# Adding the halves of three gate weights: GpSimd additions replaced by accumulating DMAs

## The chip, the cores and the metric

The kernel runs on the 8 cores of one Trainium2 chip. Each core takes 2 of the 16 rows of the batch and works alone on them. The metric is the device time in microseconds (us) of the slowest core.

## The reference, cut to what matters

```python
h = relu(layernorm(x)); x = x + (einsum('nm,bmd->bnd', adj, h) @ weight + bias)
h = relu(layernorm(x))
for _ in range(3):
    a = einsum('nm,bmd->bnd', adj, h)          # in_mat and out_mat are both adj
    av = concatenate([a, a], axis=-1)
    z = sigmoid(av @ w3.T + b3 + h @ u3.T + bu3)
    r = sigmoid(av @ w4.T + b4 + h @ u3.T + bu3)
    hv = tanh(av @ w5.T + b5 + (r * h) @ u5.T + bu5)
    h = (1 - z) * h + z * hv
x = x + h
```

x is 16 rows of 512 nodes by 256 features, adj is 512 x 512, and w3, w4, w5 are 256 x 512 each. Since both halves of av are the same array, av @ w.T equals a @ (w_left + w_right).T. So the kernel needs, for each of the three gates, the sum of two 256 x 256 halves, 256 KB each.

## The kernel before, in words

Every fp32 matmul is made of three fp32r products: each operand is split into a high part (ScalarE writes it) and a rest (VectorE or GpSimd subtracts), and high x high, rest x high and high x rest are summed in PSUM. The batch rows are s = 0 and 1. The first layer mixes nodes (`mix(0, ...)`, `mix(1, ...)`, L398), projects (`project`, L422) and adds the residual (`residual`, L784); the second norm then gives `xn` (`norm_row`, L762), `nat_hi` (ScalarE, L602) and `nat_lo` (VectorE, `norm_rest`, L771). The gated layer follows in six slots c = 0 to 5, rows in turn: TensorE mixes the state (L398), multiplies the state by U3, the mixed state by W4, W3 and W5, and the reset state by U5 (L407 to L409).

The order on each engine is written out by hand, and each engine takes its instructions in order. A step that waits holds up what stands behind it.

- SyncE issues all loads at the start, in the order x, adj, W0, x, bias, U3, then `gate_raw` for W4, W3, W5 (L257: both halves, 512 KB each), then U5 and the biases. Later it moves 32 x 32 squares of the state between partitions.
- GpSimd's list (L335 to L362) mixes `inverse_std` (L315, which VectorE's norms wait for), `adj_rest` (L320), `add_bias` (L333), `weight_rest` (L223: `w_lo` = `w_sum` - `w_hi`) and `gate_sum` (L326: `w_sum` = one half + other half). After it come four DMA issues at L366 and sixteen at L378.
- ScalarE's `split_weight(w)` (L587) waits for `w_sum_ready[w]` and writes `w_hi`. W4 is split ahead of the slots, W3 between the two `split_mixed` of slot 0, W5 and U5 ahead of slot 0's reset sigmoid (L647).
- VectorE computes `nat_lo` for row 1 of the first norm with L749, for row 0 of the second norm with L771; both read two arrays in SBUF.

GpSimd's list around the change:

```python
            add_bias(0, 1)
            gate_sum(W4, 1)
            inverse_std(2, 0)
            inverse_std(2, 1)
            add_bias(1, 0)
            add_bias(1, 1)
            weight_rest(pool, U3)
            gate_sum(W3, 0)
            weight_rest(pool, W4)
            inverse_std(3, 0)
            inverse_std(3, 1)
            weight_rest(pool, W3)
            gate_sum(W5, 2)
```

Of the kernel before, what the change touches and what calls it, by code (L numbers as in the profile page):

```python
# [1 line left out]

# [7 lines left out]
P = 128  # L28
F32 = mybir.dt.float32
F32R = mybir.dt.float32r  # L30
ALU = mybir.AluOpType
ACT = mybir.ActivationFunctionType
EPS = 1e-5


U3, W4, W3, W5, U5, W0 = range(6)

BIAS_Z, BIAS_R, BIAS_V = range(3)


def adjacency_blocks_kernel(nc, x, adj_t, l0_weight, l0_bias, gate_weights, u_weights, gate_biases, out):
    ROWS, _, T, D = x.shape
    N = T * P
    J = D // P
# [4 lines left out]
    SQUARE = 32  # L49
    G = P // SQUARE  # L50
    assert ROWS == 2 and T == 4 and J == 2

    NORMS = 4
    BACKS = SLOTS - 2
# [2 lines left out]
    with ctx:  # L62
        def sb(name, shape, dt=F32):
            return ctx.enter_context(nc.sbuf_tensor(name, shape, dt))

        def sem(name):
            return ctx.enter_context(nc.semaphore(name))

        def banks(name):
            return [ctx.enter_context(nc.psum_tensor(f"{name}{j}", [P, N], F32)) for j in range(J)]  # L70


        ps_a, ps_z, ps_r, ps_v = banks("ps_a"), banks("ps_z"), banks("ps_r"), banks("ps_v")

        mix_bank = [ps_a, ps_r] + [ps_a] * SLOTS
# [2 lines left out]
        ident = sb("ident", [P, P])  # L78
        minus_half = sb("minus_half", [P, HALF])


        staging = sb("staging", [P, T, N])
        adj_raw = staging
        squares = staging[:, 0:T // 2, :].rearrange("p a n -> p (a n)")
        landed = staging[:, T // 2:T, :].rearrange("p a n -> p (a n)")
        adj_hi = sb("adj_hi", [P, T, N], F32R)
        adj_lo = sb("adj_lo", [P, T, N], F32R)
        gate_raw = sb("gate_raw", [P, 3, 2, J, D])
        w_sum = sb("w_sum", [P, 6, J, D])
        w_hi = sb("w_hi", [P, 6, J, D], F32R)  # L90
        w_lo = sb("w_lo", [P, 6, J, D], F32R)
        bias_row = sb("bias_row", [P, D])
        bias_raw = sb("bias_raw", [P, 2, 3, J])
        gate_bias = sb("gate_bias", [P, 3, J])


        def per_row(name, shape, dt=F32):
            return [sb(f"{name}{s}", shape, dt) for s in range(ROWS)]
# [26 lines left out]
        rstd = sb("rstd", [P, NORMS, T])  # L125
        shift = sb("shift", [P, ROWS, T])
        table_probe = sb("table_probe", [P, 1])


        x_loaded = [[sem(f"x_loaded{s}_{b}") for b in range(J)] for s in range(ROWS)]  # L130
        adj_loaded = [sem(f"adj_loaded{k}") for k in range(T)]
        w_loaded = [sem(f"w_loaded{w}") for w in range(6)]
# [13 lines left out]
        w_sum_ready = [sem(f"w_sum_ready{w}") for w in range(6)]  # L146
# [18 lines left out]
        def half(b):  # L165
            return slice(b * HALF, (b + 1) * HALF)

        def tile(t):
            return slice(t * P, (t + 1) * P)
# [5 lines left out]
        def by_quadrant(rows):  # L175

            return rows.rearrange("p (g t q) -> p g t q", g=G, t=T)

        def mixed_parts(q, part, j):


            to = part[q % 2][:, j, :]
            to = to.rearrange("p (t g q) -> p g t q", g=G, t=T) if q < ROWS else by_quadrant(to)
            return to, by_quadrant(mix_bank[q][j][:])
# [9 lines left out]
        def quadrant(a):  # L194

            return slice(a * SQUARE, (a + 1) * SQUARE)

        def state_square(e, g):

            return squares[quadrant(e), g * N // G * J:(g + 1) * N // G * J]  # L200

        def landed_square(e, g):
            return landed[quadrant(g), e * N // G * J:(e + 1) * N // G * J]

        first_squares = squares.rearrange("p (e j n) -> p e j n", e=G, j=J)
        first_landed = landed.rearrange("p (j n) -> p j n", j=J)

# [10 lines left out]
        def weight_rest(engine, w):  # L220
# [1 line left out]
            engine.wait_ge(w_hi_ready[w], 1)  # L222
            engine.tensor_tensor(w_lo[:, w], w_sum[:, w], w_hi[:, w].bitcast(F32),  # L223
                                 ALU.subtract).then_inc(w_lo_ready[w], 1)

        PIECES = 2
        last_bank = [ps_v, ps_z]
# [1 line left out]
        def piece(i):  # L231
            return slice(i * (N // PIECES), (i + 1) * (N // PIECES))
# [3 lines left out]
        @block.sync  # L236
        def _(sp):
            def load_x(s, b):
                sp.dma_start(xs[s][:, half(b), :], x[s, :, half(b), :]).then_inc(x_loaded[s][b], 16)

            def load_adj(k):
                sp.dma_start(adj_raw[:, k, :], adj_t[:, k, :]).then_inc(adj_loaded[k], 16)  # L242

            load_x(0, 0)
            load_adj(0)
            load_adj(1)
            load_x(0, 1)
            load_adj(2)
            load_adj(3)
            load_x(1, 0)  # L250
            sp.dma_start(w_sum[:, W0], l0_weight).then_inc(w_loaded[W0], 16)
            load_x(1, 1)
            sp.dma_start(bias_row[:], l0_bias.partition_broadcast(P)).then_inc(bias_row_loaded, 16)
            for w, g in ((W4, 1), (W3, 0), (W5, 2)):
                if w == W4:
                    sp.dma_start(w_sum[:, U3], u_weights[:, 0]).then_inc(w_loaded[U3], 16)
                sp.dma_start(gate_raw[:, g], gate_weights[:, g]).then_inc(w_loaded[w], 16)  # L257
            sp.dma_start(w_sum[:, U5], u_weights[:, 1]).then_inc(w_loaded[U5], 16)
            sp.dma_start(bias_raw[:], gate_biases).then_inc(gate_bias_loaded, 16)

            def move_state(c):
                sp.wait_ge(state_squared, c + 1)
                if c == 0:

                    sp.wait_ge(h_init, ROWS * J)
                else:

                    sp.wait_ge(nat_lo_ready, T * (4 + c))
                for e in range(G):
                    for g in (e, (e + 1) % G, (e - 1) % G):  # L270
                        sp.dma_start(landed_square(e, g), state_square(e, g)).then_inc(near_moved[c], 16)

            def move_x2(s, quadrants):

                by_place = x2_squares[s].rearrange("p (e j n) -> p e j n", e=G, j=J)
                sp.wait_ge(x2_squared, s + 1)
                for g in quadrants:
                    for e in range(G):
                        sp.dma_start(outs[s][quadrant(e), :, tile(g)],
                                     by_place[quadrant(g), e, :, :]).then_inc(x2_moved[s], 16)  # L280


            sp.wait_ge(first_squared, 1)
            for g in range(G):
                for e in (g, (g + 1) % G, (g - 1) % G):
                    sp.dma_start(first_landed[quadrant(e), :, tile(g)],
                                 first_squares[quadrant(g), e, :, :]).then_inc(first_near_moved, 16)


            for c in range(BACKS):  # L290
                move_state(c)
                move_x2(c // 2, range(c % 2 * G // 2, (c % 2 + 1) * G // 2))


            for j in range(J):
                sp.wait_ge(out_ready, j + 1)
                sp.dma_start(out[0, j], outs[0][:, j, :]).then_inc(out_stored, 16)
            for i in range(PIECES):
                for j in range(J):
                    sp.wait_ge(out_ready, J + i * J + j + 1)  # L300
                    sp.dma_start(out[1, j, :, piece(i)], outs[1][:, j, piece(i)]).then_inc(out_stored, 16)
            sp.wait_ge(out_stored, 16 * (J + PIECES * J))

        @block.gpsimd
        def _(pool):
# [17 lines left out]
            def gate_sum(w, g):  # L323

                pool.wait_ge(w_loaded[w], 16)
                pool.tensor_tensor(w_sum[:, w], gate_raw[:, g, 0], gate_raw[:, g, 1],  # L326
                                   ALU.add).then_inc(w_sum_ready[w], 1)

            def add_bias(s, b):

# [27 lines left out]
            gate_sum(W5, 2)  # L358
            pool.wait_ge(gate_bias_loaded, 16)
            pool.tensor_tensor(gate_bias[:], bias_raw[:, 0], bias_raw[:, 1], ALU.add).then_inc(gate_bias_ready, 1)  # L360


            pool.wait_ge(first_squared, 1)
            for g in range(G):
# [17 lines left out]
        def _(pe):  # L382
# [32 lines left out]
                pe.wait_ge(w_lo_ready[w], 1)  # L415

            def project(s, t, k, i):


                to = proj_bank[s][t // HALF][:, (t % HALF) * D:(t % HALF + 1) * D]  # L420
                rows, columns = ((a_hi, w_hi), (a_lo, w_hi), (a_hi, w_lo))[i]
                return pe.matmul(to, rows[s][:, k, tile(t)], columns[:, W0, k, :],  # L422
                                 start=(k == 0 and i == HIHI and t % HALF == 0),
                                 stop=(k == J - 1 and i == LOHI and t % HALF == HALF - 1), skip_group_check=True)
# [95 lines left out]
                        for j in range(J):  # L520
                            weighted(last_bank[i][j], U5, j, rh_hi, rh_lo, False, True, piece(i)).then_inc(v_done, 1)


            WARM_TURNS = 20
            pe.wait_ge(ident_ready, 1)
            for _ in range(WARM_TURNS):
                pe.transpose(ps_v[0][:, 0:P], ident[:], ident[:])


            for b in range(J):  # L530
                nodes = range(b * HALF, (b + 1) * HALF)
# [4 lines left out]
                for j in range(J):  # L536
                    for k in nodes:
                        mm = mix(0, 0, j, k, HILO, start=False, stop=(k == T - 1))
                    if b == J - 1:
                        mm.then_inc(adj_done, 1)  # L540


            def mix_half(b):
                for j in range(J):
# [32 lines left out]
        def _(act):  # L577
# [3 lines left out]

            def split_weight(w):
                if w in (W3, W4, W5):
                    act.wait_ge(w_sum_ready[w], 1)
                else:
                    act.wait_ge(w_loaded[w], 16)
                act.activation(w_hi[:, w], w_sum[:, w], ACT.Copy).then_inc(w_hi_ready[w], 1)  # L587
# [42 lines left out]
            def slot(c):  # L630
# [52 lines left out]
                if c < SLOTS - 2:  # L683
                    for j in range(J):
                        act.wait_ge(h_new, J * c + j + 1)
                        act.activation(h_hi[s][:, j, :], h[s][:, j, :], ACT.Copy).then_inc(h_hi_ready, 1)


            act.wait_ge(ident_ready, 1)
            act.activation(table_probe[:], ident[:, 0:1], ACT.Sigmoid)  # L690
# [22 lines left out]
        def _(dve):  # L713
# [108 lines left out]
            def slot(c):  # L822
# [57 lines left out]
                else:  # L880
# [7 lines left out]
                    def last_product(i, j):  # L888
                        dve.wait_ge(v_ready, J * c + i * J + j + 1)
                        dve.tensor_tensor(v[:, j, piece(i)], v[:, j, piece(i)], z[:, j, piece(i)],  # L890
                                          ALU.mult).then_inc(zv_ready, 1)
# [4 lines left out]
                        dve.tensor_tensor(outs[1][:, j, piece(i)], v[:, j, piece(i)], rest[:, j, piece(i)],  # L896
                                          ALU.add).then_inc(out_ready, 1)


                    last_product(0, 0)  # L900
                    last_product(0, 1)
                    last_sum(0, 0)
# [2 lines left out]
                    last_product(1, 1)  # L905
                    last_sum(1, 0)
                    last_sum(1, 1)


            norm_stats(0, 0)  # L910
            norm_var(0, 0)
# [57 lines left out]
            for c in range(SLOTS):  # L969
                slot(c)  # L970


def build_program(in_shapes, out_shape):
    nc = bass.Bass("TRN2", target_bir_lowering=False)
    args = [nc.dram_tensor(name, shape, F32, kind="ExternalInput").ap() for name, shape in in_shapes.items()]
    result = nc.dram_tensor("out", out_shape, F32, kind="ExternalOutput").ap()
    adjacency_blocks_kernel(nc, *args, result)
    return nc


# [32 lines left out]
```

## Time and profile before

| | |
|---|---|
| median of 3 runs | 162.26 us (162.22 to 162.39) |
| profiled execution: span of the slowest core (core 7) | 160.2 us |
| spans of the 8 cores | 157.4 to 160.2 us |
| its own time | not listed; the median lies 2.06 us above the span |
| TensorE busy | 146.9 us, 92% |
| VectorE busy | 114.7 us, 72% |
| ScalarE busy | 76.6 us, 48% |
| GpSimd busy | 34.9 us, 22%, 53 instructions |
| DMA | 9.48 MB, mean 59 GB/s |

The span runs from the first to the last instruction of a core. Busy time is averaged over stages with different limits, so the share of an engine does not say what one of its instructions is worth: that is read from the timeline of the stage in which it stands. PE is TensorE, PEld its weight loads, DVE VectorE, ACT ScalarE, POOL GpSimd, SP SyncE; a q behind a name is that engine's queue. In the rows below, L771 and its like are lines of the kernel.

### The profile page before, as it was taken

Reading aid. Unit: us, or ns where it says so; the run is one execution under the profiler, and the core shown is the slowest. Engines: PE = TensorE matmul, PEld = TensorE weight load, DVE = VectorE, ACT = ScalarE, POOL = GpSimd, SP = SyncE. Lnnn points to the kernel's source line nnn. Section 1 sums busy time; section 2 is a strip of 40 time slices with the busy share of each in tenths; the row PEclk is TensorE's granted clock in tenths of the full one; section 3 lists DMA queues with packets and bytes.
Section 4 is the critical chain, followed back from the end, with each engine's and each line's share of the span. In section 5 each row is a group of like instructions: output and inputs, shape, how many; then the busy total and the mean of one; then the engine's idle time right before and its main releaser. Section 6 shows DMA issues by size and latency. Waiting matters only on the chain.

```text
span 160.2 us, 2547 instructions; the slowest of 8 cores (157.4 to 160.2 us)
## 1 busy us (share of the span) xinstructions
PE 146.9 (92%) x652; PEld 119.3 (74%) x652; DVE 114.7 (72%) x228; ACT 76.6 (48%) x138; POOL 34.9 (22%) x53
## 2 busy tenths in 40 slices
PE   5559999767999999999999999999999999999990
PEld 5437797636788888788888788888878888887890
DVE  0368989999478969678585886729676396544884
ACT  3156522651159566366434764248642395133831
POOL 1138691891725000400040000400004000000000
PEclk9965999995699999999999999999999999999998
DMA  4899800000002200312012110221102211012003
GB/s 116 178 223 323 297 16 0 0 2 0 2 0 58 62 17 0 82 50 56 13 33 73 43 51 4 49 61 53 35 0 59 56 45 41 0 53 80 4 0 131
DMA packets 9646, 9.48 MB, mean 59 GB/s; under 512 B 2272, under 2 KB 7264, under 8 KB 9632
## 3 DMA queue, kind: packets, MB, share of 16 engines
q1 hardware_dynamic: 8992, 8.66, 19.2%
q0 software_dynamic: 640, 0.66, 1.7%
q8 instruction: 6, 0.10, 0.2%
q14 instruction: 8, 0.07, 0.1%
HBM read 4.59 MB, written 1.05 MB: 35 GB/s over the span
## 4 chain that ended last, share of the span: by engine, by line
PE 74%; DVE 7%; issue 7%; DMA 6%; SPq 2%; ACT 1%; DVEq 1%; POOL 0%; ACTq 0%; POOLq 0%
PE ps_a L398 22%; PE ps_z L408 7%; PE ps_z L407 7%; PE ps_z L409 7%; PE ps_v L408 6%; PE ps_v L407 6%; PE ps_v L409 6%; DMA xs<-x 6%; PE ps_r L408 4%; PE ps_r L407 3%; PE ps_r L409 3%; DVE stats L725 2%; DVE xn L762 1%; SPq L242 1%; DVE nat_lo L771 1%
## 5 line engine op out<-in xcount | busy, mean ns | idle before, releaser
L378 POOL DMA_DIRECT2D staging<-staging x16 | 7.9, 499 | 64.1 <-DVE staging L818 64.1
L398 PE MATMUL ps_a<-adj_hi,nat_hi 128*128 128x512 f32 x56 | 17.6, 437 | 3.8 <-ACT nat_hi L594 3.8
L398 PE MATMUL ps_a<-adj_hi,nat_lo 128*128 128x512 f32 x56 | 18.1, 441 | 2.4 <-DVE nat_lo L771 2.4
L608 ACT ACTIVATE a_hi<-ps_a 128x512 fp32r<-128x512 f32 x14 | 8.3, 598 | 24.4 <-PE ps_a L398 24.4
L779 DVE TENSOR_TENSOR a_lo<-ps_a,a_hi 128x512 fp32r<-128x512 f32 x14 | 9.5, 685 | 12.6 <-ACT a_hi L608 12.6
L398 PE MATMUL ps_a<-adj_lo,nat_hi 128*128 128x512 f32 x56 | 17.2, 434 | 0.0
L398 PEld LDWEIGHTS ps_a<-adj_hi,nat_hi 128*128 128x128 f32 x56 | 11.7, 213 | 6.7 <-issue 4.0
L398 PEld LDWEIGHTS ps_a<-adj_hi,nat_lo 128*128 128x128 f32 x56 | 11.6, 210 | 6.6 <-issue 4.0
L846 DVE TENSOR_TENSOR r<-ps_r,hu 128x512 f32<-128x512 f32 x12 | 8.3, 692 | 9.1 <-PE ps_r L409 9.1
L398 PEld LDWEIGHTS ps_a<-adj_lo,nat_hi 128*128 128x128 f32 x56 | 12.0, 214 | 3.1
L647 ACT ACTIVATE r<-r,gate_bias 128x512 f32<-128x512 f32 x12 | 8.5, 724 | 11.5 <-DVE r L846 11.5
L870 DVE TENSOR_TENSOR v<-v,z 128x512 f32<-128x512 f32 x10 | 6.9, 693 | 9.4 <-ACT v L673 9.4
L673 ACT ACTIVATE v<-ps_v,gate_bias 128x512 f32<-128x512 f32 x10 | 6.9, 690 | 11.8 <-PE ps_v L409 11.8
L408 PE MATMUL ps_z<-a_lo,w_hi 128*128 128x512 f32 (+1 forms) x28 | 10.6, 380 | 0.0
L407 PE MATMUL ps_z<-a_hi,w_hi 128*128 128x512 f32 (+1 forms) x28 | 10.6, 378 | 0.0
L409 PE MATMUL ps_z<-a_hi,w_lo 128*128 128x512 f32 (+1 forms) x28 | 10.6, 378 | 0.0
L407 PE MATMUL ps_z<-h_hi,w_hi 128*128 128x512 f32 x24 | 9.5, 397 | 0.0
L408 PE MATMUL ps_r<-a_lo,w_hi 128*128 128x512 f32 x24 | 9.5, 397 | 0.0
L408 PE MATMUL ps_z<-h_lo,w_hi 128*128 128x512 f32 x24 | 9.5, 396 | 0.0
L409 PE MATMUL ps_z<-h_hi,w_lo 128*128 128x512 f32 x24 | 9.5, 395 | 0.0
L407 PE MATMUL ps_r<-a_hi,w_hi 128*128 128x512 f32 x24 | 9.5, 394 | 0.0
L409 PE MATMUL ps_r<-a_hi,w_lo 128*128 128x512 f32 x24 | 9.4, 394 | 0.0
(107 smaller groups left out, 352.6 us busy)
## 6 DMA issues: line engine op xcount, KB each, us to landing
staging<-staging SPq DMA_DIRECT2D x60, 32.0 KB, 1.9
gate_raw<-gate_weights SPq DMA_DIRECT2D x3, 512.0 KB, 9.7
xs<-x SPq DMA_DIRECT2D x4, 256.0 KB, 7.9
staging<-adj_t SPq DMA_DIRECT2D x4, 256.0 KB, 6.7
outs<-xs SPq DMA_DIRECT2D x32, 32.0 KB, 1.9
staging<-staging POOLq DMA_DIRECT2D x20, 32.0 KB, 1.8
w_sum<-u_weights SPq DMA_DIRECT2D x2, 256.0 KB, 10.0
out<-outs SPq DMA_DIRECT2D x2, 256.0 KB, 2.0
```

The lines of the kernel that those rows point to most:

```text
L378: pool.dma_start(landed_square(e, (e + 2) % G), state_square(e, (e + 2) % G)).then_inc(opposite_moved[c], 16)
L398: return pe.matmul(mix_bank[q][j][:], rows[s][:, k, tile(j)], columns[:, k, :], start=start, stop=stop, skip_group_check=True)
L407: pe.matmul(to, whi, hi[:, k, nodes], start=(start and k == 0), stop=False, skip_group_check=True)
L408: pe.matmul(to, whi, lo[:, k, nodes], start=False, stop=False, skip_group_check=True)
L409: mm = pe.matmul(to, wlo, hi[:, k, nodes], start=False, stop=(stop and k == J - 1), skip_group_check=True)
L608: act.activation(to, sums, ACT.Copy).then_inc(a_hi_ready, 1)
L647: act.activation(r[:, j, :], r[:, j, :], ACT.Sigmoid, bias=gate_bias[:, BIAS_R, j:j + 1]).then_inc(r_ready, 1)
L673: act.activation(v[:, j, :], ps_v[j][:], ACT.Tanh, bias=gate_bias[:, BIAS_V, j:j + 1]).then_inc(v_ready, 1)
L725: ins = dve.bn_stats(stats[:, k, t, :], (xs, x2)[k // 2][k % 2][:, t, :])
L779: dve.tensor_tensor(to, sums, high.bitcast(F32), ALU.subtract).then_inc(a_lo_ready, 1)
L846: dve.tensor_tensor(r[:, j, :], ps_r[j][:], hu[:, j, :], ALU.add).then_inc(r_sum_ready, 1)
L870: dve.tensor_tensor(v[:, j, :], v[:, j, :], z[:, j, :], ALU.mult).then_inc(zv_ready, 1)
```

## The change

Each gate's first half is loaded straight into `w_sum` by SyncE. GpSimd then waits for that load and issues a DMA of its own, which reads the second half from HBM and adds it into `w_sum`. ScalarE waits for that DMA's sixteen counts instead of for one. The buffer `gate_raw` goes. GpSimd's list keeps its order.

```diff
-        gate_raw = sb("gate_raw", [P, 3, 2, J, D])
...
-                sp.dma_start(gate_raw[:, g], gate_weights[:, g]).then_inc(w_loaded[w], 16)
+                sp.dma_start(w_sum[:, w], gate_weights[:, g, 0]).then_inc(w_loaded[w], 16)
...
             def gate_sum(w, g):
 
                 pool.wait_ge(w_loaded[w], 16)
-                pool.tensor_tensor(w_sum[:, w], gate_raw[:, g, 0], gate_raw[:, g, 1],
-                                   ALU.add).then_inc(w_sum_ready[w], 1)
+                pool.dma_start(w_sum[:, w], gate_weights[:, g, 1], accum_op=ALU.add).then_inc(w_sum_ready[w], 16)
...
                 if w in (W3, W4, W5):
-                    act.wait_ge(w_sum_ready[w], 1)
+                    act.wait_ge(w_sum_ready[w], 16)
```

## Rows read from the trace of the kernel before

**Rows 1.** Spans of three cores: first to last instruction, mean granted TensorE clock.

```profile
core 2: 158.8 us, clock 0.978
...
core 6: 157.4 us, clock 1.000
core 7: 160.2 us, clock 0.954
```

**Rows 2.** Page, chain that ended last: share of the span by engine.

```profile
PE 74%; DVE 7%; issue 7%; DMA 6%; SPq 2%; ACT 1%; DVEq 1%; POOL 0%; ACTq 0%; POOLq 0%
```

**Rows 3.** Waits of TensorE from 0 to 60 us: total, times, longest.

```profile
PE ps_a L398 <- DVE nat_lo L771: 2.4, 3, 0.9
```

**Rows 4.** Windows, core 7: length, busy PE, PEld, DVE, ACT, POOL, clock, DMA, GB/s.

```profile
30.00:37.00 7.00, 3.52 (x19) 2.11 (x18) 7.00 (x8) 3.74 (x7) 6.54 (x7) 0.95 0.00 1
37.00:44.00 7.00, 7.00 (x18) 5.50 (x19) 4.76 (x15) 1.12 (x2) 2.89 (x4) 0.56 0.00 1
```

**Rows 5.** Windows, core 6, the same columns and the same stage.

```profile
29.20:36.20 7.00, 3.53 (x19) 2.11 (x17) 7.00 (x8) 3.73 (x7) 6.51 (x7) 1.00 0.00 1
36.20:43.20 7.00, 7.00 (x30) 5.66 (x31) 6.78 (x18) 2.32 (x4) 2.92 (x4) 1.00 0.00 1
```

**Rows 6.** Timeline of VectorE, core 7: start, duration, instruction.

```profile
21.59 2.48 DVE L749 SCALAR_TENSOR_TENSOR nat_lo<-xn,rstd,nat_hi 128x256 fp32r<-128x256 f32 x2 [0.54 <-ACT nat_hi L594]
23.99 0.68 DVE L784 TENSOR_TENSOR x<-ps_z,xs 128x512 f32<-128x512 f32 x1
...
31.63 5.19 DVE L771 SCALAR_TENSOR_TENSOR nat_lo<-xn,nat_hi 128x256 fp32r<-128x256 f32 x4
```

**Rows 7.** Timeline of GpSimd, core 7.

```profile
22.31 1.47 POOL L326 TENSOR_TENSOR w_sum<-gate_raw 128x512 f32<-128x512 f32 x1
...
32.26 1.47 POOL L223 TENSOR_TENSOR w_lo<-w_sum,w_hi 128x512 fp32r<-128x512 f32 x1
33.68 1.45 POOL L326 TENSOR_TENSOR w_sum<-gate_raw 128x512 f32<-128x512 f32 x1
35.10 1.45 POOL L223 TENSOR_TENSOR w_lo<-w_sum,w_hi 128x512 fp32r<-128x512 f32 x1
...
43.66 1.29 POOL L326 TENSOR_TENSOR w_sum<-gate_raw 128x512 f32<-128x512 f32 x1
```

**Rows 8.** Groups of VectorE, core 7, 53.5 to 56.9 us: busy, mean ns.

```profile
L771 DVE SCALAR_TENSOR_TENSOR nat_lo<-xn,nat_hi 128x256 fp32r<-128x256 f32 x4 | 1.4, 419 | 0.0
```

**Rows 9.** Line L749, core 7: shortest, median, longest ns; first and last start.

```profile
L749 DVE SCALAR_TENSOR_TENSOR nat_lo<-xn,rstd,nat_hi x8: 448/482/1514, 11.2 to 22.6; 128x256 fp32r<-128x256 f32 x8
```

**Rows 10.** Timeline of TensorE, core 7.

```profile
22.50 0.28 PE L422 MATMUL ps_z<-w_hi,a_lo 128*128 128x256 f32 x1
...
36.97 0.76 PE L398 MATMUL ps_a<-adj_hi,nat_lo 128*128 128x512 f32 x1 [0.94 <-DVE nat_lo L771]
```

**Rows 11.** Page, groups of instructions: GpSimd's DMA issues.

```profile
L378 POOL DMA_DIRECT2D staging<-staging x16 | 7.9, 499 | 64.1 <-DVE staging L818 64.1
```

**Rows 12.** Page, DMA issues: count, KB each, us from issue to landing.

```profile
gate_raw<-gate_weights SPq DMA_DIRECT2D x3, 512.0 KB, 9.7
...
out<-outs SPq DMA_DIRECT2D x2, 256.0 KB, 2.0
```

**Rows 13.** Page, 40 slices of 4 us: GB/s moved by DMA.

```profile
GB/s 116 178 223 323 297 16 0 0 2 0 2 0 58 62 17 0 82 50 56 13 33 73 43 51 4 49 61 53 35 0 59 56 45 41 0 53 80 4 0 131
```

**Rows 14.** Timeline of ScalarE, core 7.

```profile
40.03 0.63 ACT L587 ACTIVATE w_hi<-w_sum 128x512 fp32r<-128x512 f32 x1
...
49.35 1.14 ACT L587 ACTIVATE w_hi<-w_sum 128x512 fp32r<-128x512 f32 x2
```

**Rows 15.** Timeline of GpSimd, core 6.

```profile
42.85 1.30 POOL L326 TENSOR_TENSOR w_sum<-gate_raw 128x512 f32<-128x512 f32 x1
```

**Rows 16.** Timeline of ScalarE, core 6.

```profile
45.78 1.14 ACT L587 ACTIVATE w_hi<-w_sum 128x512 fp32r<-128x512 f32 x2
47.54 1.34 ACT L647 ACTIVATE r<-r,gate_bias 128x512 f32<-128x512 f32 x2 [0.62 <-DVE r L846]
```

## The prediction

> **What bounds the kernel now.** I began with the spans of the cores: the slowest, core 7, takes 160.2 us, and the cores differ by 2.8 us [rows 1]. The chain that ended last is 74% TensorE and 7% VectorE [rows 2]. GpSimd, which the change relieves, has next to nothing on it. That would make the change worth nothing, if GpSimd did nothing to its neighbours. So I read TensorE's waits: 2.4 us in three waits for VectorE's `nat_lo`, 0.9 us the longest [rows 3]. The next window, 37 to 44 us, has TensorE busy for all of its 7.00 us [rows 4], and three quarters of the chain are its own. So what lets it start earlier at 37 us moves the end.
>
> Then I asked why `nat_lo` is late. Four of these VectorE instructions take 5.19 us from 31.63 us on [rows 6], and one after the other they span four reading instructions of GpSimd: its additions and subtractions follow each other without a gap at 32.26, 33.68 and 35.10 us, 1.45 us each [rows 7]. The same four-fold instruction takes 1.4 us in all, 419 ns each, where GpSimd is idle [rows 8]. Each engine gets one turn: VectorE's instruction ends shortly after GpSimd's current one. The same holds at L749, whose shortest instruction is 448 ns and whose longest, the last, is 1514 ns beside the first gate sum [rows 9]. The gate sums thus cost time on VectorE, and VectorE is what TensorE waits for.
>
> Last, the clock. After this stage core 7 was granted 0.56 over 7 us, a mixture of full 2.4 GHz and 1.2 GHz, after a stretch in which TensorE was busy 3.52 of 7.00 us [rows 4]. Core 6 idled just as long, 3.53 of 7.00 us busy, and kept the full clock [rows 5]. So the fall is not settled by this idling alone.
>
> **The change part by part.** Removed: three additions of 1.47, 1.45 and 1.29 us [rows 7]. The third, at 43.66, stands where TensorE does not wait; I cost it at nothing.
>
> First sum, 22.31 us. The last L749 drops from 1514 to 448 ns, 1.07 us [rows 9]. The residual behind it on VectorE starts at 23.99 [rows 6], and would be ready at 22.9. It also needs the projection's twelfth product, which ends at 22.50 + 0.28 = 22.78 [rows 10], so that is no bound. I take 1.0 us. The residual leads over the norm's statistics and GpSimd's rstd to `xn` and the next mixing, a chain that VectorE sets, so all of it, GpSimd's next work included, comes 1.0 us earlier.
>
> Second sum, 33.68 us. In times that are 1.0 us earlier: the subtraction for U3 (32.26 + 1.47) ends at 32.7, and `nat_lo` number two some 0.2 us behind it, at 32.9. Number three now meets no reader and takes 0.42 us [rows 8], to 33.4. Number four depends on how long GpSimd is occupied by the DMA's issue before it begins its next subtraction, the one at 35.10 in rows 7. An issue of one 32-partition copy of 32 KB takes 499 ns [rows 11]. That is the lower bound; the upper is four such, 2.0 us, for 128 partitions. At 0.5 us the subtraction comes first, and number four ends with it, near 35.0; from about 0.7 us on it passes and ends at 33.8. I take 1.0 us, since the transfer has eight times the bytes, between the ends, and so 33.8 in place of 31.63 + 5.19 = 36.82. TensorE's product, now at 36.97 [rows 10], starts 3.0 us earlier, 2.0 of them won here. With the other order it is 1.8 in all.
>
> Here a rule bears on the issue itself. The Trainium skill, page SBUF — State Buffer, section "Who interferes with whom", says that a VectorE instruction with two SBUF inputs contends with a GpSimd instruction that reads SBUF, not with one that only writes. The additions in the rows agree with its first half; by its second, an issue that only writes descriptors would leave `nat_lo` alone, and by a port held all the same I would gain nothing.
>
> Loads. SyncE's three gate loads shrink from 512 to 256 KB. Nothing waits on them: the last was landed by about 21 us, ahead of the first sum. Queued behind x, adj and W0, they are also not what x waits for; the 297 to 323 GB/s from 12 to 20 us are mostly theirs [rows 13]. Zero, with up to 0.3 us gained as the other end.
>
> The added transfers. GpSimd waits for the first half as it did, and nothing new is queued behind a wait there; after the issue it goes on. The next thing late is ScalarE's split. The landing is not in the trace: 256 KB from SBUF to HBM take 2.0 us on idle queues, and the loads 9.7 us in the crowd at the start [rows 12]. From 24 us on DMA is idle [rows 13], so I take the near row, and with the destination read as well 3.5 us. W3, issued at 33.68, is split at 40.03, 6.3 us later; W5, issued at 43.66, at 49.35, 5.7 us later [rows 7, 14]. Where the clock holds it is tighter: on core 6 W5's sum starts at 42.85 and its split at 45.78, 2.9 us, and ScalarE's next step idles 0.62 us [rows 15, 16], 3.5 us together. So nothing is lost at 3.5 us. W4 has more room: from its sum to the subtraction at 35.10 that needs its split are 12.8 us [rows 7]. Queued behind these waits on ScalarE are the first state's parts (W4), the second mixed half (W3) and the reset sigmoid (W5).
>
> Sum: 160.2 - 1.0 - 2.0 = 157.2 us of span. The profiled execution's own time is not given; the median of 162.26 us lies 2.06 us above the span, and I keep that: **159.3 us**. With the subtraction first it is 160.5 us.
>
> **The rivals.** *The clock comes back too.* The second stage idles less, by the 2 us. On core 7 the fall costs up to 2.8 us, its distance to core 6. For: less idling. Against: cores 6 and 7 idled alike and differed. If no core falls there, core 2, which had another reason to be late, would be slowest: 158.8 - 3.0 + 2.06 = 157.9 us [rows 1].
>
> *The addition's hold is not gone.* If building the descriptors keeps VectorE's second input out as the reading did, for as long as 1.4 us, or if the slowness of `nat_lo` has another cause, the change does not do what the rows promise: 162.3 us. For: no row has a DMA issue beside such an instruction. Against: the 1.4 against 5.2 us.
>
> *The accumulate lands late.* ScalarE waits for W5 in order, ahead of the reset sigmoid, and TensorE's U5 products wait for that. On core 7 there are 5.7 us, plus the 0.6 us that core 6 shows behind the split [rows 16], plus the 3.0 won elsewhere: from 9.3 us on, the change loses. At the crowded loads' 9.7 us it would be 162.7 us, and with W3 late too, up to 164. For: adding in flight has no row at all. Against: the idle queues.
>
> **How the numbers follow.** My forecast has 0.67 (the fourth `nat_lo` passing or not, 159.3 or 160.5), the clock 0.17, the hold 0.07, the late landing 0.09. A measurement of this kernel can tell 0.2%, about 0.3 us, from no change. Faster is 0.67 + 0.17 = 0.84, same 0.07, slower 0.09. The range goes from the clock case, with the loads' 0.3 us and somewhat more gained, 157.3, to the forecast's dearer end with 0.8 us for a split that waits, 161.3.
>
> **What would show it.** The last L749 and the third and fourth L771 under 0.5 us; the residual at about 23.0, the TensorE product of 36.97 at about 34; a GpSimd DMA row in place of the sum, of 0.5 to 2 us; the splits of W3 and W5 without a wait for a DMA. Wrong: L771 still at 1.4 us beside an issue, or ScalarE idle on `w_sum`.

## The result, and the profile after

The changed kernel takes 160.07 us (159.97 to 160.22, 4 runs) against 162.31 us (162.22 to 162.39, 4 runs) of the kernel before on the same chip: a ratio of 0.9874, 95% interval 0.9852 to 0.9897. That is 2.2 us faster, where 3.0 us were forecast. The spans of the eight cores are 156.4 to 158.3 us in place of 157.4 to 160.2. In some executions of any kernel here the cores of one die (0 to 3 or 4 to 7) show a lower granted clock and the time is some per cent longer: the ratios leave them out, and where nearly all were so, in the first four experiments, the spans of the other die's cores, 4 to 7, are compared.

VectorE after the change, timeline of core 6, the slowest (start, duration, instruction; L704 is L749 of before, L726 is L771, L739 is L784) [rows 6]:

```profile
21.68 1.44 DVE L704 SCALAR_TENSOR_TENSOR nat_lo<-xn,rstd,nat_hi 128x256 fp32r<-128x256 f32 x2 [0.54 <-ACT nat_hi L550]
23.04 0.68 DVE L739 TENSOR_TENSOR x<-ps_z,xs 128x512 f32<-128x512 f32 x1
...
30.70 4.86 DVE L726 SCALAR_TENSOR_TENSOR nat_lo<-xn,nat_hi 128x256 fp32r<-128x256 f32 x4
```

The same in GpSimd's timeline (L288 is the gate sum, L190 the subtraction L223) [rows 7]:

```profile
22.37 1.07 POOL L288 DMA_DIRECT2D w_sum<-gate_weights  x1
...
31.33 1.46 POOL L190 TENSOR_TENSOR w_lo<-w_sum,w_hi 128x512 fp32r<-128x512 f32 x1
32.74 0.90 POOL L288 DMA_DIRECT2D w_sum<-gate_weights  x1
33.39 1.55 POOL L190 TENSOR_TENSOR w_lo<-w_sum,w_hi 128x512 fp32r<-128x512 f32 x1
```

The two L704 end at 23.12, and the residual follows at 23.04. From the first L704 to the residual are 1.36 us, in place of 23.99 - 21.59 = 2.40: the 1.0 us of the first sum, as forecast. The four L726 take 4.86 us in place of 5.19, where some 3.2 were forecast (from 30.6 to 33.8). Cut at their own instructions, the groups of the four (shortest, median, longest ns) and the third alone show where it went:

```profile
L726 DVE SCALAR_TENSOR_TENSOR nat_lo<-xn,nat_hi x4: 414/1224/2231, 30.7 to 35.1; 128x256 fp32r<-128x256 f32 x4
```

```profile
32.99 2.23 DVE L726 SCALAR_TENSOR_TENSOR nat_lo<-xn,nat_hi 128x256 fp32r<-128x256 f32 x1
```

The third starts at 32.99 and ends at 35.22. It does not slip through while the DMA is issued (32.74 to 33.64). It stands still through the issue and through the subtraction behind it, which ends at 34.94. The fourth then meets nothing and takes 0.41 us. TensorE has one short and one long wait for them, 2.2 us in all, where it had three and 2.4 us [rows 3]; the product of 36.97 [rows 10] is now the second of the two in the row of 35.37 and starts at about 35.7, 1.3 us earlier and not 3.0:

```profile
33.22 0.47 PE L358 MATMUL ps_a<-adj_hi,nat_lo 128*128 128x512 f32 x1 [0.53 <-DVE nat_lo L726]
35.37 0.81 PE L358 MATMUL ps_a<-adj_hi,nat_lo 128*128 128x512 f32 x2 [1.68 <-DVE nat_lo L726]
```

The transfers (page, DMA issues and queues) [rows 12]:

```profile
q1 hardware_dynamic: 8992, 7.88, 18.2%
q0 software_dynamic: 1072, 1.44, 5.4%
...
w_sum<-gate_weights SPq DMA_DIRECT2D x3, 256.0 KB, 8.7
w_sum<-gate_weights POOLq DMA_DIRECT2D x3, 256.0 KB, 4.4
```

256 KB added in flight land 4.4 us after issue (4.3 to 4.6 on core 6), where I took 3.5. That is early enough on a core whose clock fell, and too late for W5 on one whose clock held. Windows of core 6 and core 7 from 36 to 43 us (columns as in rows 4), then the waits of core 7:

```profile
36.00:43.00 7.00, 7.00 (x25) 5.52 (x24) 5.24 (x18) 1.77 (x4) 3.16 (x4) 0.76 0.05 8
```

```profile
36.00:43.00 7.00, 6.92 (x29) 5.56 (x30) 6.77 (x18) 2.32 (x4) 2.45 (x3) 1.00 0.12 23
```

```profile
ACT w_hi L543 <- DMA w_sum<-gate_weights: 1.3, 1, 1.3
...
PE ps_v L367 <- DVE rh_lo L810: 0.5, 1, 0.5
```

At 0.76 of the clock core 6 has no such wait; at 1.00 core 7 has ScalarE idle 1.3 us for W5's DMA, and TensorE idle 0.5 us behind it. Cores 2, 3 and 5 are like core 7.

The W5 addition had a cost too, at a third site that my sum put at nothing. On the two cores of the kernel before that kept the full clock here (2 and 6), the first `xn` of row 1's second norm (L762, L717 after) runs beside that addition [rows 15] and takes 1.47 us in place of about 0.4. Core 6 before, then core 7 after; each row holds two instructions:

```profile
42.83 1.79 DVE L762 TENSOR_SCALAR xn<-x,meanvar,rstd 128x256 f32<-128x256 f32 x2
```

```profile
43.13 0.75 DVE L717 TENSOR_SCALAR xn<-x,meanvar,rstd 128x256 f32<-128x256 f32 x2
```

On a core whose clock fell, `xn` comes after the addition and nothing is gained: on core 7 before it starts at 45.44, and the addition ends at 44.95. And what the full-clock cores gain here, the late W5 takes back. From the end of the fourth `nat_lo` to TensorE's first product for the reset state (`ps_v<-rh_hi`) they need 16.1 us before and 16.3 to 16.4 us after.

How the spans add up: their mean over the eight cores falls from 159.1 to 157.8 us, by 1.3 us. From the timelines come 1.04 us at L704, and 0.33 us at L726 (5.19 - 4.86): 1.37 us. That the two agree is partly luck. The first L704 starts 0.3 us later after the change, in the mean of the cores (21.75 in place of 21.42 us), before either site. Behind both sites most of that comes back (16.6 us in place of 16.9 to the product for the reset state), where four cores keep the full clock in place of two. The slowest core gained more, 1.9 us of span, because the one before had lost most to the clock, 0.56 over its 7 us [rows 4] against 0.76 here.

### The profile page after: what moved, and what is told of

Same layout as the page of the kernel before. It is cut to its first block, busy times and chain, and to the rows that moved or that the text cites. A ratio compares the mean times of both kernels' runs of the same rounds, so it can differ in the third digit from the quotient of the medians.

```text
span 158.3 us, 2547 instructions; the slowest of 8 cores (156.4 to 158.3 us)
## 1 busy us (share of the span) xinstructions
PE 145.3 (92%) x652; PEld 116.6 (74%) x652; DVE 113.4 (72%) x228; ACT 76.2 (48%) x138; POOL 33.7 (21%) x53
## 3 DMA queue, kind: packets, MB, share of 16 engines
q1 hardware_dynamic: 8992, 7.88, 18.2%
## 4 chain that ended last, share of the span: by engine, by line
PE 62%; DVE 10%; SPq 8%; DMA 7%; issue 7%; POOL 2%; ACT 2%; DVEq 1%; ACTq 0%; POOLq 0%
PE ps_a L358 18%; PE ps_z L367 6%; PE ps_z L368 6%; PE ps_z L369 6%; SPq L250 6%; DMA xs<-x 6%; PE ps_v L368 5%; PE ps_v L367 5%; PE ps_v L369 5%; PE ps_r L367 3%; PE ps_r L368 3%; PE ps_r L369 3%; DVE nat_lo L726 2%; POOL xs L294 2%; DVE stats L680 1%
## 5 line engine op out<-in xcount | busy, mean ns | idle before, releaser
L358 PE MATMUL ps_a<-adj_hi,nat_lo 128*128 128x512 f32 x56 | 17.1, 423 | 2.6 <-DVE nat_lo L726 2.2
L358 PE MATMUL ps_a<-adj_lo,nat_hi 128*128 128x512 f32 x56 | 16.1, 409 | 0.0
L358 PEld LDWEIGHTS ps_a<-adj_hi,nat_hi 128*128 128x128 f32 x56 | 11.1, 204 | 5.6 <-issue 3.1
L358 PEld LDWEIGHTS ps_a<-adj_lo,nat_hi 128*128 128x128 f32 x56 | 10.8, 194 | 2.9 <-issue 0.3
```

The source lines that it names most:

```text
L358: return pe.matmul(mix_bank[q][j][:], rows[s][:, k, tile(j)], columns[:, k, :], start=start, stop=stop, skip_group_check=True)
```

## The experiments

Two theories of what the second site shows. **A**: a DMA's issue does not itself hold VectorE, but a GpSimd instruction that reads and stands ready behind it has its turn already, so VectorE's two-input instruction stands still through issue and reader. **B**: the issue holds VectorE, or lets it pass, by something else, and the reader behind has no part in it.

**One gate at a time.** In each, one gate goes by DMA, the others are GpSimd additions with both halves loaded.

```diff
+BY_DMA = (W4,)
...
-                pool.dma_start(w_sum[:, w], gate_weights[:, g, 1], accum_op=ALU.add).then_inc(w_sum_ready[w], 16)
+                if w in BY_DMA:
+                    pool.dma_start(w_sum[:, w], gate_weights[:, g, 1], accum_op=ALU.add).then_inc(w_sum_ready[w], 16)
+                else:
+                    pool.tensor_tensor(w_sum[:, w], gate_raw[:, g, 0], gate_raw[:, g, 1],
+                                       ALU.add).then_inc(w_sum_ready[w], 1)
```

> Only W4 (the one at 22 us) is summed by a DMA; W3 and W5 are GpSimd additions as before. If the gain comes from VectorE's last L749 (1.51 to 0.45 us, which the profile after shows), this alone gives 1.0 us of the 2.2 us: about 161.2 us, ratio 0.993 to 0.994. If that instruction was not on the path, or the gain is one of the clock alone, about 162.3 us.

> Only W3 (the one at 33 us, between two subtractions of GpSimd) is summed by a DMA. My prediction gave it 2.0 us; the profile after shows the fourth nat_lo only 0.3 us sooner after GpSimd's bias additions. By the prediction 160.3 us (0.988); by the profile after 162.0 us (0.998), with the third nat_lo at about 2.2 us, spanning both the issue and the subtraction behind it.

> Only W5 is summed by a DMA, which lands about 4.3 us after its issue. On cores at the full clock ScalarE should then wait some 1.3 us for it and TensorE about 0.5 us; on cores whose clock fell nothing. If the slowest core is one whose clock fell, 162.3 us (1.000); if the late landing decides, up to 162.8 us (1.003).

Compared are the spans of cores 4 to 7, also for the kernel with all DMAs early further down; one execution of 363 us of the kernel before and one of 787 us of W4 alone are left out. The kernel before: mean 158.9 us over ten executions. W4 alone: 158.1 over five, 0.75 us less (the means scatter by 0.12 us each). W3 alone: 158.75 over eleven, 0.1 us less, within the scatter. W5 alone: 159.4 over eight, 0.55 us more. So of the single gates only W4's gains clearly, W3's gives nearly nothing, against my 2.0 us, and W5's is a loss. I had expected the loss only at the full clock. The three add up to 0.3 us of gain, where the changed kernel, run again later, gained 1.6 us on the same four cores (159.0 to 157.4). So the parts do not add up, and how the gain divides is read from the timelines and not from these sums. The W5 run's core 6 shows the wait, 2.1 us on ScalarE, and behind it 0.9 us on TensorE for the rests of W5 and U5 and 0.5 us for the reset state:

```profile
ACT w_hi L552 <- DMA w_sum<-gate_weights: 2.1, 1, 2.1
PE ps_v L376 <- DVE w_lo L192: 0.9, 1, 0.9
...
PE ps_v L376 <- DVE rh_lo L819: 0.5, 1, 0.5
```

ScalarE of cores 4, 5 and 7 waits 0.2 to 0.7 us. So the size of the loss on all four is not explained by this wait alone, and stays open.

The L735 of the W3 run (L771 of before), and the DMA in it, repeat the pattern: 5.05 us in four, and a TensorE wait of 1.9 us.

```profile
PE ps_a L367 <- DVE nat_lo L735: 2.4, 2, 1.9
```

**All three DMAs in W4's place**, where GpSimd idled 2.95 us:

```diff
             gate_sum(W4, 1)
+            gate_sum(W3, 0)
+            gate_sum(W5, 2)
             inverse_std(2, 0)
...
             weight_rest(pool, U3)
-            gate_sum(W3, 0)
             weight_rest(pool, W4)
...
             weight_rest(pool, W3)
-            gate_sum(W5, 2)
```

> All three DMAs are issued in W4's place. Theory A: W3's issue where it stood cost nearly as much as the addition, and W5's landing cost 0.5 us on half of the cores. Then the subtractions for U3 and W4 follow each other at 32 us, the fourth nat_lo meets no reader and ends some 1.2 us earlier than in the changed kernel, ScalarE never waits for W5, and the time is about 158.8 us (1.2 us under the changed kernel). Theory B: the issue is harmless where it stands, and what holds nat_lo is only the number of subtractions; then moving it changes nothing beyond 0.3 us, 159.8 us.

(This expectation calls two other theories A and B: A says that the issue where it stands has a cost, B that it has none.) Cores 4 to 7: 155.65 us over eight executions, 3.2 us under the kernel before. It was run again later, with the changed kernel beside it:

> The changed kernel beside the other three, on the same chip: ratio about 0.987.

> All three DMAs in W4's place, as in the fourth experiment. On the undisturbed die that was 3.2 us under the kernel before; here 159.0 us at most, ratio 0.980 or less, 1.2 to 1.8 us under the changed kernel.

Before 161.60 us; changed 159.67 us, ratio 0.9881 (0.9859 to 0.9904); all early 158.75 us over five executions, ratio 0.9834 (0.9807 to 0.9861). That is 0.8 to 0.9 us better than the changed kernel, less than the 1.2 expected; the two intervals just touch. Its timelines, GpSimd and VectorE of core 2:

```profile
22.33 2.88 POOL L288 DMA_DIRECT2D w_sum<-gate_weights  x3
...
31.25 2.88 POOL L190 TENSOR_TENSOR w_lo<-w_sum,w_hi 128x512 fp32r<-128x512 f32 x2
```

```profile
21.62 1.43 DVE L704 SCALAR_TENSOR_TENSOR nat_lo<-xn,rstd,nat_hi 128x256 fp32r<-128x256 f32 x2 [0.54 <-ACT nat_hi L550]
...
30.63 4.13 DVE L726 SCALAR_TENSOR_TENSOR nat_lo<-xn,nat_hi 128x256 fp32r<-128x256 f32 x4
```

The four L726 take 4.13 us, 0.7 less than in the changed kernel, and ScalarE has no wait for a weight's DMA. Three issues in a row, with only waiting instructions behind them, leave the last L704 at its 0.47 us.

**A reader behind the first issue.**

```diff
             gate_sum(W4, 1)
+            weight_rest(pool, U3)
             inverse_std(2, 0)
...
-            weight_rest(pool, U3)
             gate_sum(W3, 0)
```

> In the changed kernel the last L704 runs in 0.45 us wholly beside W4's DMA issue, while the third nat_lo at L726 takes 2.23 us beside W3's. Theory A: the issue itself holds nothing; the subtraction queued right behind it already has its turn at the shared input while the DMA is still being issued. Here the subtraction for U3 stands right behind W4's issue: the last L704 should then take about 0.65 + 1.5, less 0.1: 2.0 to 2.2 us, and the residual start 1.6 us later. Theory B: the issue lets VectorE pass or not by something else in the stage; then L704 takes 0.45 us, or at most what is left behind the turn lost to one subtraction, 1.5 us, only if VectorE asks second.

161.35 us in one run, beside 162.37 of the kernel before. GpSimd of core 4, and the last L704 alone:

```profile
23.87 1.08 POOL L288 DMA_DIRECT2D w_sum<-gate_weights  x1
24.67 1.62 POOL L190 TENSOR_TENSOR w_lo<-w_sum,w_hi 128x512 fp32r<-128x512 f32 x1
```

```profile
24.14 2.45 DVE L704 SCALAR_TENSOR_TENSOR nat_lo<-xn,rstd,nat_hi 128x256 fp32r<-128x256 f32 x1
26.51 0.68 DVE L739 TENSOR_TENSOR x<-ps_z,xs 128x512 f32<-128x512 f32 x1
```

The same instruction at the same distance behind the issue's start takes 2.45 us, where it took 0.47 (in the expectation above 0.45). It starts at 24.14, 0.5 us before the subtraction (24.67), and still ends behind it. From the first L704 (23.18) to the residual are 3.3 us in place of 1.36. That is A, and against B.

**A memset between issue and reader.**

```diff
             gate_sum(W3, 0)
+            pool.memset(spare[:], 0.0)
             weight_rest(pool, W4)
```

> A memset of 8 columns, which reads nothing, stands between W3's issue and the subtraction for W4. Theory A: with only one instruction looked at ahead, the third nat_lo now passes during the issue (0.42 us) and the fourth meets the subtraction (about 1.5 to 1.9 us) or passes too (0.42 us); the four take 3.8 to 4.5 us in place of 4.86. If the subtraction's claim reaches past the memset, or the memset itself holds VectorE, nothing changes: 2.2 us and 4.9 us.

160.81 us in one run. The four take 4.91 us, as without it (L728 is L726, L191 the subtraction), and one of them 2.28 us. Either the turn is given past an instruction that reads nothing, or the memset itself holds VectorE until the subtraction does: this run does not separate the two. A DMA issue that stands ready behind an issue does not hold (all DMAs early); a memset without a reader behind it was not tried.

```profile
33.89 0.90 POOL L289 DMA_DIRECT2D w_sum<-gate_weights  x1
34.51 0.39 POOL L316 MEMSET spare<- 128x8 f32 x1
34.58 1.55 POOL L191 TENSOR_TENSOR w_lo<-w_sum,w_hi 128x512 fp32r<-128x512 f32 x1
```

```profile
L728 DVE SCALAR_TENSOR_TENSOR nat_lo<-xn,nat_hi 128x256 fp32r<-128x256 f32 x4 | 4.9, 1284 | 0.0
```

**The reader taken away.**

```diff
             gate_sum(W3, 0)
-            weight_rest(pool, W4)
             inverse_std(3, 0)
             inverse_std(3, 1)
+            weight_rest(pool, W4)
             weight_rest(pool, W3)
```

> The subtraction for W4 moves behind the rstd of row 1's second norm (about 41 us), so that behind W3's issue GpSimd has only waits. Theory A: third and fourth nat_lo take 0.42 us each, the four together 3.3 us, and TensorE's first product behind them starts 1.5 us earlier than in the changed kernel. If the DMA's issue itself holds VectorE, the third takes about 1.0 us (the rest of the issue) and the four 3.9 us. W5's issue moves 1.3 us later, so ScalarE waits longer for it than the 1.3 us of the changed kernel, and part of the gain is lost again.

159.06 us in one run. The four L726 take 3.04 us (core 4), though the issue still stands beside them, at 33.28:

```profile
31.87 1.47 POOL L190 TENSOR_TENSOR w_lo<-w_sum,w_hi 128x512 fp32r<-128x512 f32 x1
33.28 0.90 POOL L288 DMA_DIRECT2D w_sum<-gate_weights  x1
```

```profile
31.25 3.04 DVE L726 SCALAR_TENSOR_TENSOR nat_lo<-xn,nat_hi 128x256 fp32r<-128x256 f32 x4
```

```profile
L726 DVE SCALAR_TENSOR_TENSOR nat_lo<-xn,nat_hi x4: 409/678/1503, 31.2 to 33.9; 128x256 fp32r<-128x256 f32 x4
```

```profile
ACT w_hi L543 <- DMA w_sum<-gate_weights: 3.8, 2, 2.7
...
PE ps_v L367 <- DVE w_lo L190: 1.2, 1, 1.2
```

So the issue holds nothing, and the reader behind it does. The third and fourth `nat_lo` take 0.41 us each, at 33.5 and 33.9 us, both begun while the issue's row runs. The four need 3.04 us, somewhat less than the 3.3 expected. The waits show the rest of the expectation: ScalarE now idles 3.8 us for W3 and W5, and TensorE 1.2 us for the rests of W5 and U5.

**Additions kept, but moved.** The kernel before, with W3's and W5's additions right behind W4's (the same two lines moved as with the DMAs).

> The kernel before, GpSimd's additions and 512 KB loads kept, but W3's and W5's additions moved right behind W4's, where GpSimd idles 2.95 us. If place and not engine decides, the gain at nat_lo is the same as with early DMAs (the four L771 at 4.1 us), and only the 1.0 us at the last L749 is missing; the two additions take 2.9 us and end about when rstd is wanted, which may cost 0.1 us: about 160.0 us, ratio 0.986. If DMAs matter in themselves (fewer bytes at the start, GpSimd free), it stays near 161.5 us.

159.44 us, ratio 0.9863 (0.9832 to 0.9894), beside the changed kernel's 0.9881 (0.9859 to 0.9904). GpSimd and VectorE of core 5:

```profile
22.30 4.17 POOL L296 TENSOR_TENSOR w_sum<-gate_raw 128x512 f32<-128x512 f32 x3
26.73 0.70 POOL L282 TENSOR_TENSOR rstd<-vareps,minus_half 128x2 f32<-128x2 f32 x1 [0.25 <-DVE vareps L700]
```

```profile
21.59 2.47 DVE L713 SCALAR_TENSOR_TENSOR nat_lo<-xn,rstd,nat_hi 128x256 fp32r<-128x256 f32 x2 [0.54 <-ACT nat_hi L559]
...
31.61 4.12 DVE L735 SCALAR_TENSOR_TENSOR nat_lo<-xn,nat_hi 128x256 fp32r<-128x256 f32 x4
```

Moving two lines without any DMA gives as much as the change; a difference between the two can't be seen. The three additions take 4.17 us and end 0.25 us before the rstd is wanted. The time is 0.6 us under the expected 160.0, and the third site is in it: with no W5 addition beside `xn` and no late landing, the cores that kept the full clock need 15.4 us from the fourth `nat_lo` to the product for the reset state, 16.1 before. What DMAs add to the better place is the last L704: 2.47 us for the two here, 1.43 with DMAs.

**U3's subtraction moved behind the early DMAs.**

```diff
             gate_sum(W5, 2)
+            weight_rest(pool, U3)
             inverse_std(2, 0)
...
-            weight_rest(pool, U3)
             weight_rest(pool, W4)
```

> As with all DMAs early, and the subtraction for U3 moved behind them too. The second nat_lo then meets the subtraction for W4 and the rest meets none: 1.4 us less at nat_lo. But the subtraction starts at about 24 us and ends at about 25.5, after the rstd of row 0 is wanted (24.8 to 25.3), which costs 0.2 to 0.7 us; and by Theory A it holds the last L704 only if it is next in line when that starts, which it is not. 0.5 to 1.2 us under the kernel with early DMAs: about 158.0 us. If the turn is lost at rstd, equal to it.

158.35 us, ratio 0.9798 (0.9766 to 0.9830): 0.4 to 0.6 us under all early, at the low end of what was expected, and within the reach of both intervals. The four L726 fall to 3.05 us. But the last L704 takes 1.58 us, with the reader three places behind the first issue:

```profile
22.09 1.58 DVE L704 SCALAR_TENSOR_TENSOR nat_lo<-xn,rstd,nat_hi 128x256 fp32r<-128x256 f32 x1
```

```profile
21.82 2.90 POOL L288 DMA_DIRECT2D w_sum<-gate_weights  x3
23.73 2.31 POOL L190 TENSOR_TENSOR w_lo<-w_sum,w_hi 128x512 fp32r<-128x512 f32 x1
```

I had expected 0.45 us here. It ends at 23.67, just before the reader's row begins, at 23.73. So a reader further back holds it too, but it is let go before that reader is done, which is not what the reader right behind did. Theory A as I put it does not cover this: how far GpSimd gives turns ahead, and what ends the hold here, stays open.

**Both lessons together.** All DMAs early, and W4's subtraction behind `inverse_std(3, 1)`, so that nothing that reads stands ready behind an issue.

> All three DMAs in W4's place, and the subtraction for W4 behind the rstd of row 1's second norm. Nothing that reads stands ready behind a DMA issue, and only the subtraction for U3 meets nat_lo. Theory A: the last L704 0.45 us, the four L726 3.0 us, no wait for a weight's DMA, TensorE's products 1.1 us earlier than with early DMAs alone: about 157.7 us, ratio 0.976. Against it: the subtraction for W3 now ends 1.3 us later and W4's is needed at about 42 us; if either comes late for TensorE, the time is that of early DMAs alone, 158.8 us.

157.61 us (157.40 to 158.06, 6 runs) against 161.55: ratio 0.9754 (0.9724 to 0.9783), spans of 154.6 to 156.2 us. Core 5:

```profile
21.52 1.43 DVE L704 SCALAR_TENSOR_TENSOR nat_lo<-xn,rstd,nat_hi 128x256 fp32r<-128x256 f32 x2 [0.53 <-ACT nat_hi L550]
...
30.52 3.04 DVE L726 SCALAR_TENSOR_TENSOR nat_lo<-xn,nat_hi 128x256 fp32r<-128x256 f32 x4
...
40.40 1.77 DVE L717 TENSOR_SCALAR xn<-x,meanvar,rstd 128x256 f32<-128x256 f32 x2
```

```profile
22.22 2.88 POOL L288 DMA_DIRECT2D w_sum<-gate_weights  x3
...
39.17 2.53 POOL L190 TENSOR_TENSOR w_lo<-w_sum,w_hi 128x512 fp32r<-128x512 f32 x2
```

```profile
PE ps_a L358 <- DVE nat_lo L726: 0.5, 1, 0.5
```

The first site is free, 1.43 us for two L704. At the second only the subtraction for U3 still holds a `nat_lo`: 3.04 us for four L726, where 1.4 us is what four take beside an idle GpSimd [rows 8]. TensorE waits 0.5 us for `nat_lo` in place of 2.4 [rows 3]. It beats both kernels: 3.9 us under the one before, where the changed kernel was 1.9 us under it among the runs above. Something is left: W4's subtraction, now at 39.17, holds the first `xn` as the W5 addition did: 1.45 us, in the row of 40.40, which holds two. The stretch from the fourth `nat_lo` to the product for the reset state is 16.1 us on all eight cores, where the early additions showed 15.4. No run has both lessons without that hold.

## Why the prediction was right or wrong

- **The number**: the median fell by 2.2 us where 3.0 were forecast, inside the range, and that is partly luck. The second sum was 1.7 us too large. Against it stand 0.6 us more on the slowest core than in the mean of the cores, and some 0.4 us of the 2.06 us that I added for what lies outside the span: wherever the record lists both, the time is 1.6 to 1.7 us above the slowest span, with either kernel, so the profiled execution of before was a short one.
- **That GpSimd's reading, not its share of the time, is what the change acts on**: right. The last L704 and the third and fourth `nat_lo` became shorter or longer as readers of GpSimd were taken away from them or put beside them.
- **First sum, 1.0 us**: right. The last L704 fell from 1.51 to 0.47 us, the residual came 1.04 us sooner after the first L704. The W4-only run gave 0.75 us on four cores.
- **Second sum, 2.0 us**: wrong, and it is the step that failed. I had the third `nat_lo` pass during the issue because nothing would read then, and made only the fourth's fate hang on the issue's length. The third stood 2.23 us, through issue and reader, and the stage gave 0.33 us. The reader behind an issue holds VectorE before its own row begins: shown by adding such a reader (0.47 to 2.45 us) and by taking it away (4.86 to 3.04 us for four). The length of the issue was also off: GpSimd was occupied 0.65 us (32.74 to 33.39) until the next instruction's row begins, not the 1.0 us I took; the DMA's row is 0.90 us long and overlaps it.
- **The third addition, costed at nothing**: right for core 7, from whose rows I worked, and wrong at the full clock, where it held the first `xn` for 1.1 us (1.47 in place of 0.40). The late landing of W5 used that up, on the cores where it came.
- **The clock**: counted as a rival, and a part of it came. I did not count on it. How often the clock held goes with how long `nat_lo` held TensorE up. In the profiled executions the stretch from the fourth `nat_lo` to the reset gate's first sum (`r`) was at the full clock on 2 of 8 cores before and on 2 of the 12 cores 4 to 7 of the single-gate kernels (5.1 to 5.2 us for the four); on 12 of 24 in the changed kernel, twice, and with the memset (4.9 us); on 14 of 20 with early DMAs, twice, the first time cores 4 to 7 alone, and with early additions (4.1 us); and on all 32 in the four kernels with 3.0 to 3.8 us (a reader behind the first issue, the reader taken away, U3's subtraction moved, both lessons). With the early additions a core whose clock fell needed 16.9 us to the product for the reset state, one that kept it 15.4. So a part of what the later kernels gain is the clock. These are single executions of kernels that differ in other things too, and that the smaller idling alone caused it was not shown.
- **The issue's hold as a rival**: its price was about right at the second site, its reason was not. The rule of the Trainium skill that I cited (SBUF — State Buffer, "Who interferes with whom") is borne out by the run without a reader, where the third and fourth `nat_lo` ran beside an issue in 0.41 us each; I had applied it to the issue alone and not to the queue behind it.
- **The late landing**: 3.5 us was too little, it is 4.4. I had put 3.5 us as the limit on a core at full clock; on the cores past it TensorE idled 0.5 us, and they were not the slowest. The nearest row, a plain store of 2.0 us, was too near for a transfer that adds.
- **The loads**: nothing waited on the halved loads, as taken. Whether fewer bytes at the start gave some tenths was not tried alone.

## What to carry to other kernels

When an instruction moves off an engine, look at its neighbours in the queue on both sides, not only at what it frees: here the gain hung on whether a reader stood ready behind the DMA's issue. Look for every instruction that runs beside the one you move, at the place it leaves and at the place it goes to: the W4 subtraction, moved away from `nat_lo`, held `xn` instead. Price a shared input by the victim's durations with and without the neighbour; in this kernel that found 2.4 us of waits behind an engine that is 22% busy. And try the better place first: two moved additions gave what three accumulating DMAs gave.

## What the runs showed of the hardware

- VectorE's two-input instruction waits for a GpSimd reader whose row has not begun, when only a DMA issue stands before it (also with a memset in between): 2.23 us and 2.45 us in place of 0.41 and 0.47.
- `xn`, a VectorE instruction that reads one array of 128x256 and two scalars per partition, took 1.47 us beside a GpSimd addition of 1.30 us, and 0.40 us beside none.
- A 256 KB transfer that adds to its destination lands 4.4 us after issue, 3.9 to 4.8 over the cores of the changed kernel; issued three in a row, up to 8 us. In the changed kernel it is issued in 0.85 to 1.07 us, and the next instruction's row begins 0.65 us after it began (0.8 us in the run with a reader behind the first issue). An estimate from the queues' shares of the 16 engines' span: the three took (5.4% x 158.3 - 1.7% x 160.2) / 3 = 1.9 us of all sixteen each, the three plain halves that fell away (19.2% x 160.2 - 18.2% x 158.3) / 3 = 0.65 us each: about three times a plain load.
